# One block for the first stage and the first experts, late result pairs and routing steps set anew, in a three-stage hybrid kernel

## The diff under test

The programs of the first experts become generators. Inside the first stage's block each engine takes their slot 0 in the last of its 11 closing units and then runs the rest; SyncE starts them once all keys and values of the first stage are in place. Pairs 0 to 4 use one PSUM bank for the turned rows and one for gate and up, and the experts' buffers lie over those of the first stage. Routing steps start one slot later there, as do pad stores. Results of pairs 0 to 2 are no longer scattered ahead of batch 3's rows in the first experts. 13 pairs instead of 11 are left to the attention block, six of them ahead of the power in slot 16. In the last attention body steps 9 to 14 are reordered, step 11 has another bank and no wait for the heads, and batch 2 scatters 14 times instead of 18.

```diff
-PARTS_AT = 212960
+PARTS_AT = 229344 - 2 * RANKS * D * 4
 RESULTS = 22
-LATER = 11
+LATER = 13
+THEN_SLOTS = 1
...
+    THEN = DRAIN - THEN_SLOTS
...
+            sp.wait_ge(kv_sb, NT)
+            run_all(then.sync(sp))
...
+            slots = then.tensor(pe)
             for u in range(UNITS, UNITS + DRAIN):
                 finish(u // QUADS, u % QUADS, B - 1)
                 route(UNITS * (B - 1) + u)
+                if u >= UNITS + THEN:
+                    advance(slots)
+            run_all(slots)
 
...
+    TOGETHER = ((0, 1), (2,), (4,), (5,), (6,), (7,), (8,), (9, 11), (10, 12), (13,), (14,))
+    PLACED = len(TOGETHER) - 2
...
+class Banks:
+
+
+    def __init__(self, alone, hidden, alone_banks, banks):
+        self.alone, self.hidden = alone, hidden
+        self.x, self.gate_up, self.down = (self.choice(i, alone_banks, banks) for i in range(3))
+
+    def choice(self, i, alone_banks, banks):
+
+        def of(u):
+            return alone_banks[i][u % len(alone_banks[i])] if u < self.alone else banks[i][u % len(banks[i])]
+        return of
+
+    def before(self, of, u):
+
+        return max((v for v in range(max(0, u - 4), u) if of(v) == of(u)), default=None)
+
...
+def advance(slots):
+    return next(slots, None)
+
+
+def run_all(slots):
+    for _ in slots:
+        pass
+
...
+        banks_route_last = banks_route[0:3] + [ps[:, 5, :]]
         ROUTE = {10: 0, 11: 1, 12: 2, 16: 4, 17: 5, 18: 6, 20: 7, 22: 8, 24: 9, 26: 10, 29: 11, 30: 12, 31: 13}
-        ROUTE_LAST = {10: 0, 11: 1, 12: 2, 13: 4, 14: 5, 15: 6, 16: 7, 17: 8, 18: 9, 19: 10, 21: 11, 22: 12, 23: 13, 24: 14}
+        ROUTE_LAST = {10: (0,), 11: (1,), 12: (2,), 13: (4,), 14: (5,), 15: (6,), 16: (7,), 17: (8,), 19: (11,),
+                      20: (9,), 21: (10, 12), 26: (13,), 29: (14,)}
...
-            table = ROUTE_LAST if last(b) else ROUTE
-            if b >= 1 and slot in table:
-                yield table[slot], b - 1
+            if last(b):
+                for step in ROUTE_LAST.get(slot, ()):
+                    yield step, b - 1
+            elif b >= 1 and slot in ROUTE:
+                yield ROUTE[slot], b - 1
                 if slot == UNITS - 1:
-                    yield table[slot] + 1, b - 1
+                    yield ROUTE[slot] + 1, b - 1
+
+        def banks_of(b):
+            return banks_route_last if last(b) else banks_route
...
-                for k in slots_of(((23, UNITS, 2),), slot):
+                for k in slots_of(((22, UNITS + 0 - 3, 2),), slot):
                     yield 2, k
 
         def results_at(slot, b):
 
             if b < 0:
-                for i in slots_of(((0, 7, 1), (17, 19, 2)), slot):
-                    yield LATE_PAIRS[i]
+                for i in slots_of(((0, 6, 1), (17, 21, 2)), slot):
+                    if i < LATER:
+                        yield LATE_PAIRS[i]
...
-                        if step == 11:
+                        if step == 11 and not last(b):
                             pe.wait_ge(head_ready, KV * b + u // GROUP)
-                        routing.tensor(pe, step, f, banks_route)
+                        routing.tensor(pe, step, f, banks_of(b))
...
-        together = ((0, 1), (2,), (4,), (5,), (6,), (7,), (8,), (9, 11), (10, 12), (13,), (14,))
-        placed = len(together) - 2
-
-        def steps_at(u):
-
-            if u < len(together):
-                for step in together[u]:
+        def steps_at(u, first):
+
+            if 0 <= u - first < len(Routing.TOGETHER):
+                for step in Routing.TOGETHER[u - first]:
                     yield step, B - 1
 
-        def scatters_at(u, scattered):
-
-            left = (Routing.ALL - scattered) // 2
-            if u < left:
-                yield B - 2, scattered + 2 * u
-                yield B - 2, scattered + 2 * u + 1
-            at = 2 * (u - max(left, placed))
-            if left <= u and 0 <= at < Routing.ALL:
+        def started(first, scattered):
+            return first + max((Routing.ALL - scattered) // 2, Routing.PLACED)
+
+        def scatters_at(u, first, scattered):
+
+            at = scattered + 2 * (u - first)
+            if scattered <= at < Routing.ALL:
+                yield B - 2, at
+                yield B - 2, at + 1
+            at = 2 * (u - started(first, scattered))
+            if 0 <= at < Routing.ALL:
                 yield B - 1, at
                 yield B - 1, at + 1
 
-        def results_at(u, scattered, last):
-
-            left = (Routing.ALL - scattered) // 2
+        def results_at(u, first, scattered, last):
+
+            start = started(first, scattered)
+            early = first + max(6, (Routing.ALL - scattered) // 2)
             pairs = TILES // 2 if last else TILES // 2 - LATER
-            if 6 <= u < placed:
-                yield u - 6
-            if u == max(left, placed) + Routing.ALL // 2:
-                for v in range(placed - 6, pairs):
+            if early <= u < start:
+                yield u - early
+            if u == start + Routing.ALL // 2:
+                for v in range(max(0, start - early), pairs):
                     yield v
+
+        def pads_at(u, last):
+
+            at = u - (17 if last else 18)
+            if 0 <= at < E // 4:
+                yield 4 * at
...
-                if use == "f":
-                    lightning(nc, X, ident, ps, d, routing, xs_dram, tables_loaded, first_loads, x_loaded)
-                    scattered = 8
+                final = use == "g"
+                first, scattered = (0, 14) if final else (THEN_SLOTS, 8)
+                split = Banks(0, 5, (), ((0, 2), (3, 4), (6, 7))) if final else Banks(
+                    THEN_SLOTS + 4, 5, ((0,), (4,), (7, 6)), ((0, 2), (4, 3), (7, 6)))
+                if final:
+                    attention(nc, X, ident, ps, d, area, turned_area, routing, xs_dram, held_results, lambda sp: load_down(sp, "g"))
+                ffn = experts(nc, ident, ps, use, of_routing, nc.sbuf_base, split, routing, w_gu, w_d[use], xs_dram,
+                              results, lambda u: steps_at(u, first), lambda u: scatters_at(u, first, scattered),
+                              lambda u: results_at(u, first, scattered, final), lambda u: sums_at(u, final),
+                              lambda u: sums_at(u, final), lambda u: pads_at(u, final), out_rows if final else None,
+                              weights_ready(use))
+                if final:
+                    alone(nc, ffn)
                 else:
-                    attention(nc, X, ident, ps, d, area, turned_area, routing, xs_dram, held_results, lambda sp: load_down(sp, "g"))
-                    scattered = 18
-                final = use == "g"
-                experts(nc, ident, ps, use, routing, w_gu, w_d[use], xs_dram, results, steps_at,
-                        lambda u: scatters_at(u, scattered), lambda u: results_at(u, scattered, final),
-                        lambda u: sums_at(u, final), lambda u: sums_at(u, final), out_rows if final else None,
-                        weights_ready(use))
+                    lightning(nc, X, ident, ps, d, routing, xs_dram, tables_loaded, first_loads, x_loaded, ffn)
                 held_results = results
 
```

More of the change, by code:

```diff
@@ L11 @@
+from collections import namedtuple
 from contextlib import ExitStack, contextmanager
@@ L263, in steps_at @@
                 step = unit - (f + 1) * UNITS - FINAL
-                if 0 <= step < routing.STEPS:
+                if 0 <= step < Routing.STEPS:
                     yield step, f
@@ L1330, in experts @@
     FLUSH = 4
-    PADS_AT = 17
     PADS = 4
     LOADED = [COVERED[sum(t >= n for n in (2 * TT, 3 * TT, 3 * TT + TT // 2))] // 2 for t in range(NT)]
[L1334 to L1364, removed]
@@ new lines, in experts, with sem @@
+    place_at = Overlay(nc, name, at)
+    sb = place_at.take
+    def sem(n):
+        return signal(f"{name}_{n}")
+    xs = sb("xs", [P, RING, 2, ROW])
+    xts = sb("xts", [P, 2, 2 * KD * P])
+    gate = sb("gate", [P, 2, 2, INTER])
+    h = sb("h", [P, 2, 2, P])
+    hts = sb("hts", [P, 2, 2 * P])
+    loaded = [sem(f"loaded{i}") for i in range(RING)]
+    turned, xt_sb, gu_ready, silu_done = sem("turned"), sem("xt_sb"), sem("gu_ready"), sem("silu_done")
+    h_zero, h_ready, h_turned, ht_sb = sem("h_zero"), sem("h_ready"), sem("h_turned"), sem("ht_sb")
@@ new lines, in experts, with place, from_list @@
+    down_ready, y_ready, pads_stored = sem("down_ready"), sem("y_ready"), sem("pads_stored")
+    out_stored = sem("out_stored")
+    bank_h = banks.hidden
+    bank_route = [ps[:, 1, :]] * 4
+    starts = [sum(tiles for _, tiles in PHASES[:n]) // 2 for n in range(len(PHASES))]
+    assert place_at.at <= RESULTS_AT
+    def place(u):
+        n = max(n for n, start in enumerate(starts) if start <= u)
+        return n, u - starts[n]
+    def from_list(eng, engine, u, first, most):
+        n, at = place(u)
+        if at == 0:
+            routing.wait_tiles(eng, n)
```

(98 more changed lines are left out.)

283 lines of the change are left out of this document (144 added, 139 removed).

## The computation

```python
x = L0_attn_a_x                                   # (4, 512, 256)
x = x + attn_a(layernorm(x), ...)                 # 16 heads of 16, chunked linear attention with decay, rmsnorm, gate
x = x + ffn(layernorm(x), Wgate, Wgu, Wd)
x = x + attn_b(layernorm(x), ...)                 # 16 query heads, 4 key heads, rotary, softmax
x = x + ffn(layernorm(x), Wgate, Wgu, Wd)

def ffn(x, gate_weight, gate_up_proj, down_proj): # 2048 tokens, 32 experts, INTER 96
    probs = softmax(x @ gate_weight.T)
    top_vals, top_idx = top_k(probs, 8)           # kept until their share of the sum reaches 0.8
    combine = ...                                 # (tokens, 32): renormalised shares of the kept experts
    for e in range(32):
        g, u = split(x @ gate_up_proj[e].T)
        acc += (silu(g) * u) @ down_proj[e].T * combine[:, e]
    return acc
```

## The kernel as it stood

| | us |
|---|---|
| median of 3 runs (lowest, highest) | 1300.77 (1299.33, 1307.68) |
| the profiled execution, and its span | 1293.51, 1291.7 |
| TensorE busy | 923.7 |
| GpSimd busy | 642.1 |
| VectorE busy | 583.7 |
| ScalarE busy | 543.1 |
| mean granted clock of TensorE | 0.869 |

### One profiled run, no edit

The page is one execution under the profiler, slowest core; times in us unless marked ns, Lnnn a source line. Parts: engine busy times, 40 slices in busy tenths (PEclk is TensorE's granted clock), DMA queues, the critical chain, the costliest instruction groups (busy, mean ns, idle before and its releaser), DMA issues. The chain is left out here.

```text
span 1291.7 us, 20646 instructions
## 1 busy us (share of the span) xinstructions
PE 923.7 (72%) x5504; PEld 688.0 (53%) x5504; DVE 583.7 (45%) x2104; ACT 543.1 (42%) x1088; POOL 642.1 (50%) x636
## 2 busy tenths in 40 slices
PE   6999888516636888887487979675567268888860
PEld 4666555316525777776343534332256257777750
DVE  4557768551601222226775776534226012222366
ACT  5333466203302444445287766553124034444430
POOL 2557487765565555551700013535434655555550
PEclk9999999757857999999699989787679579999985
DMA  9700022226455655563321011242254566555666
GB/s 347 278 1 1 11 82 73 82 92 197 144 192 187 213 164 174 156 197 119 125 92 56 30 45 47 94 179 93 82 181 143 180 200 219 162 170 163 201 222 232
DMA packets 93231, 181.64 MB, mean 141 GB/s; under 512 B 18985, under 2 KB 73788, under 8 KB 92736
## 3 DMA queue, kind: packets, MB, share of 16 engines
q1 hardware_dynamic: 68544, 114.19, 27.3%
q0 software_dynamic: 24576, 66.13, 14.1%
HBM read 96.34 MB, written 92.27 MB: 146 GB/s over the span
## 5 line engine op out<-in xcount | busy, mean ns | idle before, releaser
L1295 POOL DMA_INDIRECT result_rows<-ys,result_slots x288 | 285.9, 993 | 231.3 <-ACT ys L1508 123.4
L981 POOL DMA_INDIRECT expert_rows<-route_rows,index x224 | 223.8, 999 | 112.4 <-issue 97.0
L1946 ACT ACTIVATE b_probs<-ps 128x1024 f32<-128x1024 f32 x128 | 128.1, 1031 | 64.5 <-PE ps L1795 32.7
L1447 PE MATMUL ps<-w_gu,f_xts 128*128 x576 | 114.3, 344 | 36.5 <-issue 18.4
L1447 PE MATMUL ps<-w_gu,g_xts 128*128 x576 | 114.0, 344 | 31.5 <-ACT g_xts L1490 22.5
L1540 DVE SCALAR_TENSOR_TENSOR f_h<-ps,f_xs,f_gate 128x96 f32<-128x96 f32 x144 | 39.2, 313 | 189.8 <-ACT f_gate L1497 114.0
L1447 PEld LDWEIGHTS ps<-w_gu,f_xts 128*128 128x128 f32 x576 | 98.2, 201 | 39.9 <-issue 39.8
L1540 DVE SCALAR_TENSOR_TENSOR g_h<-ps,g_xs,g_gate 128x96 f32<-128x96 f32 x144 | 39.0, 313 | 177.0 <-ACT g_gate L1497 88.4
L1447 PEld LDWEIGHTS ps<-w_gu,g_xts 128*128 128x128 f32 x576 | 98.4, 201 | 34.4 <-issue 34.1
L1807 PE MATMUL ps<-b_probs,b_v_pad 128*32 128x512 f32 x512 | 77.9, 684 | 15.8 <-issue 9.0
L1508 ACT COPY ys<-ps 128x512 f32<-128x512 f32 x144 | 84.9, 590 | 6.9 <-PE ps L1466 3.5
(11 more groups left out here) (362 smaller groups left out, 1916.0 us busy)
## 6 DMA issues: line engine op xcount, KB each, us to landing
parts<-result_rows SPq DMA_DIRECT2D x32, 896.0 KB
f_xs<-expert_rows SPq DMA_DIRECT2D x144, 160.0 KB
g_xs<-expert_rows SPq DMA_DIRECT2D x144, 160.0 KB
expert_rows<-pad_rows SPq DMA_DIRECT2D x64, 160.0 KB
w_gu<-in_Wgu SPq DMA_DIRECT2D x1, 6144.0 KB, 17.4
expert_rows<-pad_rows SPq DMA_DIRECT2D x1, 5120.0 KB, 40.4
result_rows<-ys,result_slots POOLq DMA_INDIRECT x288
f_w_d<-in_Wdown SPq DMA_DIRECT2D x1, 4096.0 KB, 30.0
```

The costliest lines, as they stand in the source:

```text
L981: self.nc.gpsimd.indirect_dma_start(xs, bass.IndirectOffsetOnAxis(self.index[:, f, t, r:r + 1].bitcast(U32), 0), self.x_rows(f)[:, t, :], ...
L1295: self.nc.gpsimd.indirect_dma_start(self.y_dram, bass.IndirectOffsetOnAxis(self.slots[:, i, j:j + 1].bitcast(U32), 0), self.ys[:, i, j, :] ...
L1447: ins = nc.tensor.matmul(ps[:, bank_gu[u % 2], j * GU:(j + 1) * GU], xts[:, u % 2, o:o + P], w_gu[:, k, bass.ds(experts[j] * GU, GU)], sta ...
L1946: nc.scalar.activation(probs[:, u % RING, :, :], ps[:, 2 * (u % 2):2 * (u % 2) + 2, :], ACT.Exp, scale=float(HD) ** -0.5).then_inc(exp_don ...
```

## Timing with the edit

New time over old: 1.0056, so slower.

| | us |
|---|---|
| after: median of 42 runs (lowest, highest) | 1309.94 (1302.0, 1320.57) |
| before, timed beside it: median of 42 runs (lowest, highest) | 1303.2 (1289.86, 1309.65) |
| ratio, 95% interval | 1.0056, 1.0039 to 1.0074 |
| after, the profiled execution, and its span | 1309.46, 1307.7 |

The change makes the kernel slower by 0.56%, about 7 us (0.0056 x 1303.2 = 7.3). The profiled execution of before (1293.51) is some 10 us under its own median, so the two spans differ by 16 us where the kernels differ by 7.

The account below looks back on a forecast made before the run. TensorE carries most work (924 of 1292 us), but serial chains between stages and engines standing still while GpSimd issues scatters were taken as the limits where the change acts. Sum: 1300.8 - 5 + 2 - 6 = 1291.8 us, range 1277 to 1305.

Parts of the forecast that it names:

- Four more scatters in the last expert block fall in GpSimd's idle time: Second experts: four scatters of batch 2 moved there from the last attention body were to cost nothing; no term in the sum.
- The saving in the last attention body: Last attention body: reordered steps remove the position products' 13.06 us wait for VectorE; 6 us gain counted, as stops return elsewhere.
- The merged block: First boundary: first experts in one block with the first stage, first transposes some 11 us earlier; 5 us gain counted.
- inside a stretch where it has slack: First experts: GpSimd makes up 6 issues of 1.28 us from three omitted early result pairs, before batch 3's indices.
- The late pairs: Second boundary: 14 issues instead of 8 follow the power, last near 649, and the first exponential waits; 2 us lost.
- the other side: Each expert stage: earlier tile loads and a scatter backlog lengthen stops about 10 us, giving about 1310 us; slower by over 1%: 0.13.
- within 1%: Whole kernel: time within 1% of before, given chance 0.51, against 0.36 for faster and 0.13 for slower by over 1%.

## Review

### Why the prediction was wrong

The kernel became slower by 0.56% (1309.94 us for 1303.2), where 1291.8 us was forecast with a range of 1277 to 1305. **The main cause is the four scatters of batch 2 that the change takes out of the last attention body and leaves to the head of the second experts.** With 6, 10 and 14 scatters left for that place, the stretch from the first tile load of the second experts to the first pad store took 51.3, 58.1 and 64.2 us: (64.2 - 51.3) / 8 = 1.6 us per scatter, a little more than the 1.28 us from one issue to the next. Moving four there, with nothing else of the change but a result pair less ahead of batch 3's rows, made the kernel 0.72% slower (0.45 to 1.00%), and keeping four more in the attention body, with the result pairs as before, made it 0.45% faster (0.10 to 0.80%). The other parts alone moved it by 0.11 to 0.13%, each with an interval that holds zero.

1. **"Four more scatters in the last expert block fall in GpSimd's idle time": this is the step that failed.** GpSimd does have idle time there, some 10 us before batch 3's index is ready, and it still has it after the change (8.85 us before, 13.34 after). But the scatters are issued ahead of it, in one unbroken run at the start of the block, and from some 8 to 11 us into the run until it ends ScalarE, VectorE and TensorE do nothing: before the change ScalarE stood 5.92 us and began again at 957.08, behind a run that ended at 955.21; after it, 10.83 us, behind a run that ended at 965.77. Batch 3's chain of routing steps runs on those engines. Its statistics and its normalised rows are made while the run goes on, but ScalarE's copy of the turned rows comes only behind the run: at 957.56 before and 968.41 after, though TensorE had turned them at 950.90 and 956.37. The first scatter of batch 3, which waits for the index at the chain's end, comes 28 to 32 us behind the run's end, with 6, 10 or 14 scatters in it, and GpSimd's idle time is the wait for it. Idle time of GpSimd behind a chain cannot take up scatters that lie ahead of the chain.

2. **The saving in the last attention body was overestimated.** The new step order does take away TensorE's wait of 13.06 us before the position products. The prediction counted 6 us for it, after a deduction for stops that would return. Nothing of it was left that can be told: with the new order and 18 scatters the kernel took 1306.55 us beside 1305.45 (ratio 1.0012), its last body 84.2 us beside 83.7, with ScalarE 14.44 us idle before an exponential a few microseconds on. Taking four scatters out of that body gave nothing either: 84.1 us. With both the body took 81.4 us, which is within the spread of kernels whose body is unchanged (81.9 to 83.7), and 79.6 us in the full change. What the two together give back of the loss at the head isn't settled: the ratios with and without the new order at 14 scatters (1.0047 and 1.0072) have intervals that overlap.

3. **The merged block starts as foreseen, but doesn't gain 5 us.** The statistics stayed near 287, as said, the routing rows came 6 us earlier (291.05 for 297.40), and the first pad rows are stored 4 us earlier (350.8 for 355.0 us). The prediction then let the six issues that fall away ahead of batch 3's rows be made up "inside a stretch where it has slack". They are not: with the block merged and nothing else, 22 result scatters come as one run that ends near 406 us, for 14 ending near 401, TensorE stands 14.60 us behind it instead of 9.11, and the last list's loads begin 6.5 us later than before. The kernel took 1304.55 us beside 1302.14 (ratio 1.0013, 0.9984 to 1.0042). It is the same mistake as in point 1, in the first experts. That the longer run takes the gain back is the reading of this trace, not tested by itself.

4. **The late pairs lose locally, more than the 2 us forecast.** The prediction had the first exponential wait for the last late scatter already in the kernel before. That was misread: its row there names TensorE's logits, with 0.36 us of idle time. In the full change it does wait for the scatter (9.66 us idle). From the attention block's start it comes 2.7 us later with the late pairs alone and 5.7 us later in the full change (47.5 us for 41.8). Counted from the start of the last issue it came 2.2 us later with the late pairs alone (651.34 to 653.53) and 5.3 us later in the full change (649.14 to 654.47). By the Trainium skill, "DMA: Bandwidth & Descriptors", section "Anatomy of one DMA — SWDGE (gpsimd) path", a transfer takes about 2.0 us plus its bytes over 436e3. For the 128 KB of one result scatter (128 rows of 256 float32) that gives an estimate of 2.3 us; the trace with the late pairs alone agrees, the one of the full change doesn't, and what made it longer there isn't known. On the whole kernel the late pairs can't be seen: 1.0011 alone, and without them the change still costs 0.70%.

5. **The mechanism that came is the one named for the other side:** a backlog of scatters without early results lengthens the stops of the other engines. It was priced at 10 us for each expert stage and about 1310 us in all. The kernel ended there, but by other amounts, so that the number agrees is luck: 5 us at the head of the second experts, and in the first experts about what the merge had gained. The band "within 1%", the likeliest of the three by the prediction, did come, on the slower side. The profile before showed the danger: an unbroken run of ten scatters until 955.2 us, three engines starting again right behind it, and with them the copy in batch 3's routing chain, at 957.56.

The 5.3 us at the head and the 7 us of the whole kernel are not the same sum: the first exponential comes 5.7 us later, the last body is some 4 us shorter, and the two profiles differ by 16 us in all. That the scatters are the main cause rests on the kernels with 6 and 14 left, not on adding stretches up.

Open: why the other engines stop while GpSimd issues scatters back to back. In the kernel before VectorE's row names ScalarE's gate as its releaser and TensorE's row names VectorE's product, so at this place the two wait behind ScalarE, whose own releaser is "remote". The trace's semaphore events show what ScalarE waits for: the signal that a pair's gate and up product is done. It is seen at 957.05 before and at 966.67 after, 0.03 and 0.02 us ahead of the gate, although the record of that product ends at 950.41 and 955.67 and TensorE goes on to later instructions. Whether TensorE's work, whose ends are modelled in the profile, or only its signal was late isn't shown, and no run here took the scatters' data, their queue or their issue apart.

### What to carry to other kernels

Before work of one engine is moved into "its idle time", look on which side of a dependent chain that time lies: idle time behind the chain's head is worth nothing to work that is issued ahead of it. Where other engines stand still during a run of issues, as they do here during back-to-back indirect scatters, count each issue of the run at its full pitch (the start of one to the start of the next) on everything behind it, and move issues towards stretches where taking some away doesn't shorten anything (here: the last attention body, 83.7 us with 18 scatters, 84.1 with 14 and 84.6 with 22). A wait that goes away in a stretch full of such stops is worth little until a run without that wait alone says otherwise.

### What the runs showed of the hardware

- While GpSimd issued indirect scatters every 1.28 us (0.97 of issue, 0.30 idle) without a break, ScalarE stood 2.22, 5.92 and 10.15 us at the end of runs of 6, 10 and 14 scatters, and began again 1 to 3 us behind the run's end. VectorE and TensorE stood as well, 6.58 and 4.72 us with 10, 11.93 and 9.52 us with 14, waiting for ScalarE and for each other by their rows. In the first 8 to 12 us of the runs of 10 and 14 all three still worked.
- The signal of TensorE that ended ScalarE's stop was seen 1.5, 6.6 and 11.9 us after the record of its matmul had ended, in the kernels with runs of 6, 10 and 14 scatters (961.75, 957.05 and 965.42 us; the records end at 960.23, 950.41 and 953.51).
- The price of a scatter in front of the routing chain was 1.6 us of the stretch. In the midst of softmax attention, spread two or three to a slot, it had no price that shows: the body took 84.1 us with four fewer, 83.7 as before, and 84.6 with four more.
- Taken away alone, TensorE's wait of 13.06 us moved the kernel by 0.12% to the slower side, with an interval of -0.15 to +0.40%.
